# A block list dealt to lanes, and 24 instead of 16 expert blocks woven into the last attention steps

## The chip, the cores and the metric

One core of a Trainium2 chip. The metric is device time in microseconds (us), median of three runs. The engines are TensorE (PE in the profile; its weight loads are PEld), VectorE (DVE), ScalarE (ACT), GpSimd (POOL) and SyncE (SP), which only issues DMAs. Each works through its own queue in order and waits on semaphores.

## What is computed

A gated cross-attention layer, then a gated mixture of experts, on 8192 tokens of 128 numbers, all in float32:

```
x = x + tanh(g_xattn) * attention(layernorm(x), ctx, ctx)      # 128 batches of 64, 16 heads of 8, rotary
logits = xt @ gate_w.T + gate_b                                # xt = layernorm(x), 8192 tokens, 8 experts
top_v, top_i = top_k(logits, 2)
h0 = einsum('td,ehd->eth', xt, w0) + b0                        # hidden 256
h1 = einsum('td,ehd->eth', xt, w1) + b1
out_all = einsum('eth,edh->etd', h0 * silu(h1), w2) + b2
x = x + tanh(g_ffn) * sum of softmax(top_v) * out_all of the two chosen experts
```

## The kernel before

**Attention in steps.** The tokens are 64 tiles of 128. A software pipeline runs one step after another; in step s each stage works on tile s - lag. The lags that matter: SCORE 6, PROB 7, BACK 8, WO 9 (output projection, new x), a normalisation group on GpSimd every second step, XN2 11, GATE 12 (logits), TOP 13, ROUTE 16 and PLACE 17 (every fourth step, for four tiles: counts, places, routing weights), SCATTER 18. The last score is in step 69, the last PROB in step 70, the last scatter in step 81. `steps` writes this order for every engine.

**Scatter and blocks.** GpSimd writes each tile's rows, twice, into `rows_by_expert`: a region for each expert, with a row's weight and its slot in the result beside it (L891, two indirect DMAs a tile, `place_i` says where). The expert work then goes by blocks of 128 rows of one region, 136 in all, in laps of eight. A block j uses slot j % 8 of the rings `rows` (65 KB a slot) and `wall` (one expert's weights, 450 KB a slot). Its stages, each one block step apart: rows turned (L714) and copied by ScalarE (L828), index and weight copied by VectorE (L1218, L1219), hidden matmuls (L742), silu on ScalarE (L836), product on VectorE (L1228), result matmuls (L725), bias (L1237), weighting on ScalarE (L842), and an indirect DMA on GpSimd to `results_by_slot` (L963). The index copy of block j waits until the result scatter of block j - 8 has landed, since it overwrites the ring `home_i` that this DMA reads.

**The list.** Which rows and which expert a block takes is worked out on the chip. In step 61, once 48 tiles are placed, VectorE counts the full blocks of each expert (`count_blocks`, L1032 to L1037) and writes 88 words (`list_words`, L1045 to L1080) in expert order; after the last attention step it writes the words of the other 48 blocks. A word holds the first row, the expert, and one bit: whether the block eight places earlier had another expert. SP sends the words through memory and reads them back; it loads `rows` for each block and `wall` only where the bit is set (L500, L503). The eight blocks of the first lap are always loaded, and so are the first eight of the second list.

**The weave.** `WOVEN` laps of blocks are written into the last steps of the attention: after the step's own work every engine does two block steps. Before, that is the last eight steps, 74 to 81, and 16 block steps (0 to 15). Block step n does the rows of block n, the hidden matmuls of n - 1, the product of n - 2 and the result of n - 3. After the weave come VectorE's second list and a loop over the other laps, and at the end the two results of each token are gathered and added to x (L544, L1268, L979, L549).

## Time and profile before

| | us |
|---|---|
| median of 3 runs (668.02 to 669.76) | 669.59 |
| the profiled execution | 669.49 |
| its span in the trace | 667.1 |
| TensorE busy | 560.1 (84%) |
| VectorE busy | 492.4 (74%) |
| GpSimd busy | 448.3 (67%) |
| ScalarE busy | 444.5 (67%) |

Moved by DMA: 101.84 MB. The execution has four parts: attention to about 374, its drain with the woven blocks to about 436, blocks alone to 623, and the gathering of results to the end. The busy shares are averages over these; each part has its own bound. TensorE's clock has two levels, 1.2 and 2.4 GHz; the column PEclk gives the mean granted share, 1.00 being 2.4. An idle time stands in square brackets behind a row with what ended it; "issue" means that the profile shows nothing that was waited for.

### The profile page before, as it was taken

What the parts mean: (1) busy time and instruction counts of PE and PEld (TensorE: products, weight loads), DVE (VectorE), ACT (ScalarE), POOL (GpSimd) and SP (SyncE); (2) the same over time, 40 slices, a digit from 0 to 9 for tenths busy, and PEclk for the clock granted to TensorE, in tenths of its full rate; (3) what the DMA queues carried; (4) which work ended last, traced back from release to release, by engine and by line L of the source; (5) the groups of instructions that cost most, each with busy time, mean ns of one, the idle gap of its engine ahead of it and who ended that gap; (6) DMA issues with size and microseconds to landing.
All of it is one profiled execution on the core that took longest, in us unless ns stands there. A gap on an engine that the chain in (4) does not pass through costs nothing.

```text
span 667.1 us, 22918 instructions
## 1 busy us (share of the span) xinstructions
PE 560.1 (84%) x6379; PEld 457.8 (69%) x6379; DVE 492.4 (74%) x1895; ACT 444.5 (67%) x1217; POOL 448.3 (67%) x644
## 2 busy tenths in 40 slices
PE   0779999999899999999879669599999999999300
PEld 0456767777577777777656458599899999999200
DVE  6468999999789999999989635656566656655332
ACT  1467888888678888888858647367677766666200
POOL 5533347888768888888767767776566666655465
PEclk9989999999899999999989959999999999999755
DMA  3231212323213223221116318755976799999398
GB/s 101 45 87 53 64 48 67 84 74 90 67 57 80 72 65 100 65 77 57 38 42 212 105 41 265 247 158 91 365 256 207 236 347 324 336 359 355 131 325 313
DMA packets 86012, 101.84 MB, mean 153 GB/s; under 512 B 16627, under 2 KB 66198, under 8 KB 85927
## 3 DMA queue, kind: packets, MB, share of 16 engines
q1 hardware_dynamic: 77223, 83.80, 40.8%
q0 software_dynamic: 8448, 16.93, 7.1%
q8 instruction: 42, 0.69, 0.5%
q14 instruction: 43, 0.35, 0.2%
q10 hardware_dynamic: 256, 0.07, 0.1%
HBM read 92.80 MB, written 25.91 MB: 178 GB/s over the span
## 4 chain that ended last, share of the span: by engine, by line
PE 56%; DMA 12%; SPq 9%; DVE 8%; issue 7%; ACT 3%; POOL 3%; ACTq 1%; DVEq 0%; POOLq 0%
PE ps L742 10%; PE ps L603 8%; PE ps L663 8%; PE ps L589 8%; PE ps L725 6%; DMA rows<-rows_by_expert 5%; PE ps L647 4%; DMA k_bd<-results_by_slot 3%; SPq L439 3%; PE ps L636 3%; SPq L503 2%; DMA results_by_slot<-yw,home_i 2%; PE ps L714 2%; PE ps L683 2%; PE ps L686 2%
## 5 line engine op out<-in xcount | busy, mean ns | idle before, releaser
L963 POOL DMA_INDIRECT results_by_slot<-yw,home_i x136 | 133.6, 982 | 74.7 <-DVE home_i L1218 47.5
L891 POOL DMA_INDIRECT rows_by_expert<-routed,place_i x128 | 126.3, 987 | 36.0 <-issue 33.1
L742 PE MATMUL ps<-rows_t,wall 128*128 128x128 f32 x1088 | 147.6, 280 | 0.0
L742 PEld LDWEIGHTS ps<-rows_t,wall 128*128 128x128 f32 x1088 | 136.1, 197 | 0.1
L1228 DVE SCALAR_TENSOR_TENSOR act_t<-ps,wall,silu 128x128 f32<-128x128 f32 x272 | 82.9, 347 | 69.6 <-ACT silu L836 55.4
L836 ACT ACTIVATE silu<-ps,wall 128x128 f32<-128x128 f32 x272 | 85.2, 364 | 63.6 <-PE ps L742 63.6
L725 PE MATMUL ps<-wall,act_t 128*128 128x128 f32 x544 | 87.1, 283 | 10.1 <-DVE act_t L1228 6.1
L774 ACT COPY probs_t<-ps 128x512 f32<-128x512 f32 x128 | 69.1, 589 | 38.2 <-PE ps L603 37.9
L603 PEld LDWEIGHTS ps<-ident,probs 128*128 128x128 f32 x512 | 55.9, 143 | 54.8 <-issue 30.8
L1118 DVE TENSOR_REDUCE peak<-ps 128x16 f32<-128x1024 f32 x64 | 77.6, 1213 | 5.3 <-PE ps L589 5.2
L589 PE MATMUL ps<-k_bd,q_rot 64*64 64x512 f32 x512 | 71.5, 628 | 11.4 <-DMA k_bd<-k_rot 5.8
L725 PEld LDWEIGHTS ps<-wall,act_t 128*128 128x128 f32 x544 | 72.3, 193 | 12.1 <-DVE act_t L1228 6.7
L663 PE MATMUL ps<-turned,kq_by_dim 128*128 128x256 f32 x256 | 74.1, 413 | 6.0 <-DVE rope_mul L1097 3.8
L1125 DVE TENSOR_TENSOR probs<-ps,peak 128x1024 f32<-128x1024 f32 x64 | 78.4, 1225 | 0.2
L813 ACT ACTIVATE probs<-probs 128x512 f32<-128x512 f32 x128 | 72.8, 617 | 5.0 <-DVE probs L1125 4.9
L603 PE MATMUL ps<-ident,probs 128*128 128x128 f32 x512 | 71.8, 284 | 1.1 <-ACT probs L813 1.0
L842 ACT ACTIVATE yw<-y_sb,weight 128x128 f32<-128x128 f32 x136 | 54.3, 399 | 10.5 <-DVE y_sb L1237 10.4
L663 PEld LDWEIGHTS ps<-turned,kq_by_dim 128*128 128x128 f32 x256 | 44.4, 193 | 16.2 <-DVE rope_mul L1097 4.8
L1097 DVE TENSOR_TENSOR rope_mul<-ps,by_dim 128x512 f32<-128x512 f32 x64 | 44.1, 689 | 12.8 <-PE ps L663 9.2
L778 ACT COPY turned<-ps 128x512 f32<-128x512 f32 x75 | 45.1, 601 | 12.2 <-PE ps L617 8.5
L784 ACT COPY v_bd<-ps 64x128 f32<-64x128 f32 x128 | 34.5, 269 | 21.4 <-PE ps L647 18.8
L714 PE MATMUL ps<-ident,rows 128*128 128x128 f32 x136 | 40.0, 294 | 6.3 <-DMA rows<-rows_by_expert 4.9
(153 smaller groups left out, 1067.9 us busy)
## 6 DMA issues: line engine op xcount, KB each, us to landing
wall<-weights_by_expert SPq DMA_DIRECT2D x136, 450.0 KB
rows<-rows_by_expert SPq DMA_DIRECT2D x136, 65.0 KB
k_bd<-results_by_slot SPq DMA_DIRECT2D x16, 512.0 KB, 5.0
x_sb<-in_x SPq DMA_DIRECT2D x64, 64.0 KB, 2.1
ctx_in<-in_ctx SPq DMA_DIRECT2D x64, 64.0 KB
k_bd<-k_rot SPq DMA_DIRECT2D x256, 16.0 KB
out<-x_sb SPq DMA_DIRECT2D x16, 256.0 KB, 4.4
results_by_slot<-yw,home_i POOLq DMA_INDIRECT x136
```

The lines of the kernel that those rows point to most:

```text
L589: last = nc.tensor.matmul(score_ps[64 * b:64 * b + 64, u, :], q_rot[rows_u, n, 2 * h + b, :], k_bd[rows_u, n, :, P * h + 64 * b:P * h + 64 ...
L603: last = nc.tensor.transpose(pt_ps[:, u, j * P:(j + 1) * P], probs[:, r, u, 2 * j:2 * j + 2, :].rearrange("p h k -> p (h k)"), ident[:])
L663: last = nc.tensor.matmul(proj_ps[:, 256 * turn:256 * turn + 256], w[:, turn, :], turned[:, r:r + 2, src, :], start=True, stop=True)
L725: last = nc.tensor.matmul(ps[:, result_bank(ii, r), 0:D], act_t[:, r, c, :], wall[:, q, 2 * H + c * D:2 * H + (c + 1) * D], start=(c == 0) ...
L742: last = nc.tensor.matmul(ps[:, 2 * r + w, c * P:(c + 1) * P], wall[:, q, w * H + c * P:w * H + (c + 1) * P], rows_t[:, r, :], start=True, ...
L813: nc.scalar.activation(v, v, ACT.Exp, scale=SCALE).then_inc(exp_done, 1)
L836: nc.scalar.activation(silu[:, r, c, :], ps[:, 2 * r + 1, c * P:(c + 1) * P], ACT.Silu, bias=wall[:, (k - HIDDEN) % 8, WALL - 2 + c:WALL - ...
L891: nc.gpsimd.indirect_dma_start(out=rows_dram, out_offset=bass.IndirectOffsetOnAxis(ap=place_i[:, row, slot:slot + 1], axis=0), in_=routed[ ...
L963: nc.gpsimd.indirect_dma_start(out=result_dram, out_offset=bass.IndirectOffsetOnAxis(ap=home_i[:, r, :], axis=0), in_=yw[:, r, :], in_offs ...
L1118: nc.vector.tensor_reduce(peak[:, r], v, AX.X, ALU.max).then_inc(peak_done, 1)
L1125: nc.vector.tensor_tensor(probs[:, r], v, peak[:, r].unsqueeze(3).to_broadcast([P, 2, 8, S]), ALU.subtract).then_inc(shifted, 1)
L1228: last = nc.vector.scalar_tensor_tensor(act_t[:, r, c, :], ps[:, 2 * r, c * P:(c + 1) * P], wall[:, (k - GLU) % 8, WALL - 4 + c:WALL - 3 + c],
```

## The change

Three things.

1. The list is dealt to lanes. Slot l of the ring belongs to expert l: within a list, expert l's blocks fill lane l from its first lap on, as many as there are laps. What an expert has beyond that fills the places that other lanes leave free, in order of lanes; an unused place counts as the lane's own expert. Both lists use this rule. `list_words` is longer for it, and nine small instructions at the start of the kernel work out each place's lap and lane.
2. `WOVEN` is 3 instead of 2.
3. The weave begins in step 70 instead of 74: 24 block steps in the last twelve steps.

```diff
-WOVEN = 2
+WOVEN = 3
...
-        if k >= LAP + SCATTER - 8:
-            for n in range(2 * (k - LAP - SCATTER + 8), 2 * (k - LAP - SCATTER + 9)):
+        if k >= LAP + SCATTER - 12:
+            for n in range(2 * (k - LAP - SCATTER + 12), 2 * (k - LAP - SCATTER + 13)):
                 block_step(n // 8, n % 8)
...
+            nc.vector.tensor_scalar(cell_over[:], cell_marks[:], cell[:, 0:1], None, ALU.is_le).then_inc(lst, 1)
+            dve.wait_ge(lst, 1)
+            nc.vector.tensor_reduce(cell_lap[:, 0:1], cell_over[:], AX.X, ALU.add).then_inc(lst, 1)
...
+                nc.vector.tensor_scalar(own_e[:, 0, :], counts[:], float(laps), None, ALU.min).then_inc(lst, 1)
...
+                nc.vector.tensor_tensor(spill[:, 0, :], counts[:], own_e[:, 0, :], ALU.subtract).then_inc(lst, 1)
+                nc.vector.tensor_scalar(spill[:, 1, :], own_e[:, 0, :], -1.0, float(laps), ALU.mult, ALU.add).then_inc(lst, 1)
...
-                        list_words(count_blocks(0, marks_full, full), full, full, None, 0)
+                        nc.vector.memset(taken[:], 0.0).then_inc(lst, 1)
+                        n = list_words(count_blocks(cells_made + 1, marks_full, full), full, taken, EARLY // 8, 0)
...
-            list_words(n + 6, left, weight_e, taken[:, 0:1], 1)
+            list_words(n + 1, left, taken, (BLOCKS - EARLY) // 8, 1)
```

What this does to the queues, at three places. In these rows, L891 and L963 (after: L911 and L983) are the row scatters and the result scatters.

GpSimd in steps 71 to 76, before:

```order
L891 DMA rows_by_expert<-routed,place_i 66688x130 x4
L907 TENSOR_TENSOR neg_mean<-mv,minus_one 128x4
L909 TENSOR_TENSOR var_eps<-mv,eps 128x4
L911 TENSOR_TENSOR rstd<-var_eps,minus_half 128x4
L914 TENSOR_TENSOR shift<-neg_mean,rstd 128x4
L891 DMA rows_by_expert<-routed,place_i 66688x130 x2
L938 TENSOR_TENSOR odds1<-odds,one 128x4
L940 TENSOR_TENSOR share<-odds1,minus_one 128x4
L942 TENSOR_TENSOR routed<-share,tgate 128x4
L945 TENSOR_TENSOR routed<-routed,odds 128x4
L891 DMA rows_by_expert<-routed,place_i 66688x130 x4
L963 DMA results_by_slot<-yw,home_i 16384x128
```

The same engine from step 71 to the middle of step 73, after:

```order
L911 DMA rows_by_expert<-routed,place_i 66688x130 x2
L983 DMA results_by_slot<-yw,home_i 16384x128
L911 DMA rows_by_expert<-routed,place_i 66688x130 x2
L927 TENSOR_TENSOR neg_mean<-mv,minus_one 128x4
L929 TENSOR_TENSOR var_eps<-mv,eps 128x4
L931 TENSOR_TENSOR rstd<-var_eps,minus_half 128x4
L934 TENSOR_TENSOR shift<-neg_mean,rstd 128x4
L983 DMA results_by_slot<-yw,home_i 16384x128 x2
L911 DMA rows_by_expert<-routed,place_i 66688x130 x2
L958 TENSOR_TENSOR odds1<-odds,one 128x4
```

The first result scatter stands behind the row scatters of step 71 instead of 75, and from then on every step has two of them.

TensorE in step 71 and at the head of step 72, before (o_sb and routed are turned, mixed is turned back, then the output projection and the logits):

```order
L620 MATMUL ps<-ident,o_sb 128x128
L623 MATMUL ps<-ident,routed 128x128
L683 MATMUL ps<-ident,mixed 128x128 x2
L686 MATMUL ps<-wo_gated,turned 128x128
L689 MATMUL ps<-by_row,turned 128x8
L620 MATMUL ps<-ident,o_sb 128x128
```

After:

```order
L636 MATMUL ps<-ident,o_sb 128x128
L639 MATMUL ps<-ident,routed 128x128
L699 MATMUL ps<-ident,mixed 128x128 x2
L702 MATMUL ps<-wo_gated,turned 128x128
L705 MATMUL ps<-by_row,turned 128x8
L730 MATMUL ps<-ident,rows 128x128
L758 MATMUL ps<-rows_t,wall 128x128 x4
L730 MATMUL ps<-ident,rows 128x128
L741 MATMUL ps<-wall,act_t 128x128 x2
L758 MATMUL ps<-rows_t,wall 128x128 x4
L636 MATMUL ps<-ident,o_sb 128x128
```

Between two steps of the attention's drain stand the matmuls of two blocks.

VectorE in step 61, the last rows of the first list and the first of the next step, before:

```order
L1075 SCALAR_TENSOR_TENSOR blk_row<-blk_e,blk_row 128x1 [waits block_list_step]
L1077 SCALAR_TENSOR_TENSOR blk_code<-blk_em,blk_new 128x1
L1080 SCALAR_TENSOR_TENSOR blk_word<-blk_row,blk_code 128x1 [waits block_list_step]
L1097 TENSOR_TENSOR rope_mul<-ps,by_dim 128x512 [waits rope_added,proj_done]
L1118 TENSOR_REDUCE peak<-ps 128x16 [waits score_done]
```

After:

```order
L1151 TENSOR_SCALAR blk_row<-blk_row 128x1
L1152 TENSOR_TENSOR blk_code<-blk_code,blk_new 128x1
L1155 TENSOR_TENSOR blk_word<-blk_row,blk_code 128x1 [waits block_list_step]
L1157 TENSOR_TENSOR taken<-spill,spill_a 128x8
L1160 TENSOR_SCALAR taken<-taken,spill_a 128x8 [waits block_list_step]
L1163 TENSOR_TENSOR taken<-taken,spill 128x8 [waits block_list_step]
L1166 TENSOR_TENSOR taken<-taken,own_e 128x8 [waits block_list_step]
L1184 TENSOR_TENSOR rope_mul<-ps,by_dim 128x512 [waits rope_added,proj_done]
```

The list is 46 rows long in that place instead of 24, and the number of full blocks already taken from each expert is now worked out ahead of the next step's rope multiply.

## Rows read from the trace of the kernel before

**Rows 1.** Windows: stretch and length, busy us per engine, PEclk, DMA share, GB/s.

```profile
60.00:370.00 310.00, 298.37 (x4122) 218.84 (x4121) 293.59 (x1000) 253.74 (x585) 232.76 (x379) 0.98 0.27 78
374.00:391.00 17.00, 7.04 (x72) 4.99 (x71) 6.64 (x47) 6.71 (x14) 12.64 (x21) 0.69 0.10 32
447.00:466.00 19.00, 19.00 (x173) 19.00 (x172) 12.17 (x65) 14.09 (x54) 12.82 (x14) 1.00 0.53 97
540.00:620.00 80.00, 76.38 (x636) 72.80 (x635) 47.45 (x245) 53.21 (x196) 47.39 (x50) 1.00 0.96 335
```

**Rows 2.** Timeline of TensorE: start, us, engine, line, operation, idle time before it.

```profile
451.88 1.06 PE L742 MATMUL ps<-rows_t,wall 128*128 128x128 f32 x8
...
595.47 1.06 PE L742 MATMUL ps<-rows_t,wall 128*128 128x128 f32 x8
596.85 0.32 PE L714 MATMUL ps<-ident,rows 128*128 128x128 f32 x1 [0.33 <-DMA rows<-rows_by_expert]
...
620.12 1.06 PE L742 MATMUL ps<-rows_t,wall 128*128 128x128 f32 x8
```

**Rows 3.** The page's DMA queues: packets, MB, share of 16 engines.

```profile
q1 hardware_dynamic: 77223, 83.80, 40.8%
```

**Rows 4.** Timeline of VectorE: the first list's first row and what follows the list.

```profile
329.91 0.15 DVE L1032 TENSOR_TENSOR fill<-base,bases 128x8 f32<-128x8 f32 x1
...
334.58 0.69 DVE L1097 TENSOR_TENSOR rope_mul<-ps,by_dim 128x512 f32<-128x512 f32 x1
```

**Rows 5.** Timeline of TensorE: the first matmul after each of the two lists.

```profile
335.33 1.21 PE L663 MATMUL ps<-turned,kq_by_dim 128*128 128x256 f32 x4 [3.81 <-DVE rope_mul L1097]
...
431.08 0.71 PE L725 MATMUL ps<-wall,act_t 128*128 128x128 f32 x4 [4.58 <-DVE act_t L1228]
```

**Rows 6.** Timeline of VectorE at the start of the kernel.

```profile
12.53 0.17 DVE L1027 COPY base<-bases 128x8 f32<-128x8 f32 x1
```

**Rows 7.** Timeline of GpSimd from step 70 on.

```profile
377.57 1.03 POOL L891 DMA_INDIRECT rows_by_expert<-routed,place_i  x1 [0.82 <-POOL routed L945]
...
397.20 0.96 POOL L891 DMA_INDIRECT rows_by_expert<-routed,place_i  x1 [1.51 <-issue]
...
401.86 0.99 POOL L963 DMA_INDIRECT results_by_slot<-yw,home_i  x1 [1.17 <-issue]
...
434.09 0.99 POOL L963 DMA_INDIRECT results_by_slot<-yw,home_i  x1 [0.30 <-issue]
...
445.67 0.98 POOL L963 DMA_INDIRECT results_by_slot<-yw,home_i  x1 [0.30 <-issue]
```

**Rows 8.** Timelines: block 19's index copy, block 20's matmuls; landings of L891, 374 to 437.

```profile
438.85 0.15 DVE L1218 CAST home_i<-rows 128x1 int32<-128x1 f32 x1 [2.06 <-PE ps L714]
...
440.29 1.06 PE L742 MATMUL ps<-rows_t,wall 128*128 128x128 f32 x8
...
DMA to landing us min/median/max: 2.3/2.6/5.4
```

**Rows 9.** Timeline of VectorE: the second list's first and last row.

```profile
424.37 0.16 DVE L1032 TENSOR_TENSOR fill<-base,bases 128x8 f32<-128x8 f32 x1
...
429.71 0.16 DVE L1080 SCALAR_TENSOR_TENSOR blk_word<-blk_row,blk_code 128x1 int32<-128x1 f32 x1
```

**Rows 10.** Timeline of TensorE: one woven block at half clock, start to start.

```profile
397.92 0.42 PE L714 MATMUL ps<-ident,rows 128*128 128x128 f32 x1
...
400.69 0.42 PE L714 MATMUL ps<-ident,rows 128*128 128x128 f32 x1
```

**Rows 11.** Timeline of ScalarE: a table switch in step 76.

```profile
401.01 1.28 ACT L818 ACT_TABLE_LOAD   x1
402.31 0.20 ACT L818 ACTIVATE odds<-gap 128x4 f32<-128x4 f32 x1
```

**Rows 12.** Timeline at the end of the blocks: last weighting, last scatter.

```profile
623.22 0.40 ACT L842 ACTIVATE yw<-y_sb,weight 128x128 f32<-128x128 f32 x1 [0.50 <-DVE y_sb L1237]
...
625.09 0.98 POOL L963 DMA_INDIRECT results_by_slot<-yw,home_i  x1 [0.30 <-issue]
```

More of the change, by code:

```diff
@@ L1048, in list_words @@
                     dve.wait_ge(lst, n)
[L1049 to L1055 removed]
+                    src, dst = dst, spill_b if dst is spill_a else spill_a
@@ L1086, in step @@
+                return n
+            cells_made = 9
+            lst_early = cells_made + 45
             def step(ii, k):
```

181 lines of the change are left out of this document (125 added, 56 removed).

## The prediction

> **What bounds the kernel now.** Read the windows first [rows 1]. From 60 to 370 us TensorE is busy 298 of 310 us and VectorE 294: attention is bound by both, so what is put on either stays in the time. From 374 to 391 TensorE works 7 of 17 us and GpSimd 12.6; with the 0.3 us that its queue needs ahead of each indirect DMA, GpSimd is the bound. From 447 to 466 TensorE is full: the blocks run at its pace. From 540 to 620 it is not: the DMA engines are busy 96% of the stretch.
>
> The TensorE timeline prices the difference. The row "L742, x8" is one block's hidden matmuls. Blocks 28 to 135 start at 451.88 and 620.12, 168.2 us for 107 blocks [rows 2]. The undisturbed pace is 1.45 us (57 of the 107 spacings between them are 1.44 or 1.45), 155.1 us in all. The other 13.1 us are late starts such as the one behind 595.47, where the next rows are turned at 596.85 [rows 2] and not 0.9 us later, with "rows" as releaser: a load of 128 x 130 numbers that stands behind weight loads of 128 x 900.
>
> How many weight loads there are the page does not count, since each issue is conditional. I routed the drawn inputs as the reference does: 1401, 1266, 4381, 1471, 3562, 2468, 1370 and 465 rows to the experts, far from equal. A list in expert order then changes a slot's expert 97 times. The bytes agree: 97 x 0.461 = 44.7 MB, with rows 9.1, x, context and keys 12.6, expert weights at the start 3.7, results and output 12.6 and small ones 1.1, makes 83.8; the queue's row says 83.80 [rows 3].
>
> **The change, part by part.** The sum is made against the profiled execution, 669.49 us (span 667.1 and 2.4 around it), 0.1 below the median.
>
> Weight loads. By the new rule the same counts give 14 loads in the first list and 15 in the second: 29 for 97, 31.3 MB less. Outside the first lap, 97 - 8 loads cost 13.1 to 13.4 us, some 0.15 each, but only because they follow one another; loads one by one are hidden (the pace of 447 to 466 has GB/s to spare at 97 [rows 1]). The eight forced loads at the first lap of the second list do follow one another: 8 x 0.15 = 1.2. Gain **-12.0**; bounds 0 (if something else makes the late starts) and -13.4.
>
> First list, on VectorE in step 61. Before it is 24 rows, 329.91 to 334.58, of which two wide ones take 1.4; the other 22 take 3.25, 0.148 each [rows 4]. Now there are 46 rows, 22 more: +3.3. TensorE waited 3.81 us for the rope multiply behind it [rows 5], so nothing hides it, and the key DMAs that SP queues behind the list's words move by nearly as much. **+3.2**, bounds 1.5 and 4.5.
>
> Lane constants: nine new rows between the base copy at 12.53 [rows 6] and the first statistics, which follow it at once, where ScalarE and TensorE have nothing yet: 9 x 0.148, **+1.3**, bounds 0 and 1.8. Two more iotas on GpSimd end long before 12.53: nothing.
>
> The weave. Blocks 0 to 7 move from steps 74 to 77 into 70 to 73, and 16 to 23 join steps 78 to 81. GpSimd decides what that is worth. From 377.57, the first row scatter of step 70, to 445.67, the result scatter of block 20, its queue holds 24 row scatters, two norm groups, two share groups and the results of blocks 0 to 19 [rows 7]. After the change it holds exactly the same work before block 20's scatter, in another order. Only two gaps exceed its usual 0.3 us: 1.51 and 1.17 [rows 7], 2.1 us too much, because the blocks were not yet there; with blocks from step 70 on they close, and block 20's scatter starts at 443.6. TensorE hangs on these scatters: block 11's, at 434.09 [rows 7], let the index copy of block 19 go at 438.85 (the row names turned rows as releaser, but the scatter's landing is what ended then), and block 20's matmuls followed 1.4 later [rows 8], 6.2 from scatter j - 9 to block j. A landing took 4.7 there, among weight loads; row scatters landed in 2.6 in the median [rows 8]. Block 19's scatter at 442.3 thus lets block 28 go between 446.4 and 448.5.
>
> The second list now follows on VectorE after block step 23 instead of 15. It had 29 rows from 424.37 to 429.87 [rows 9] and TensorE lost 4.58 us [rows 5]; with 42 rows it is 13 x 0.148 = 1.9 longer, 7.4. What hides it is GpSimd's backlog: block step 23 waits for block 14's scatter, 12 scatters ahead of block 20's, 12 x 1.29 (blocks 11 to 20 [rows 7]) = 15.5 before 443.6, at 428.1; landed at 430.7, the block step's own work done at 431.7, the list at 439.1. TensorE then needs five blocks to reach block 28, 7.25, and one of them at half clock as after the earlier gap (2.77 instead of 1.45 [rows 10], +1.3): 447.7, within the other pair. So block 28 comes at 447.7 instead of 451.88: **-4.2**. Bounds: -5.5 (the earlier of the pair) and +13 (below). If the backlog were gone, the list would cost its full 7.4.
>
> ScalarE: the silu table is now loaded first in step 70, so the exp of step 72 needs a switch and a switch back, as in step 76 before: two loads more, 1.28 each, the next activation 0.02 behind [rows 11]. GpSimd's queue covers 2.6 us there: 0.
> The Trainium skill speaks against this: "ScalarE: Activation LUTs", What ACT_TABLE_LOAD costs, puts a drain of about 1.38 us on each switch besides the load. The row shows none: load at 401.01, exp at 402.31. By the page the first block's result would come 1.4 us later, where GpSimd has no slack, and the sum would be 658.2 and not 656.8.
>
> The end. GpSimd issues its last scatter at 625.09, while the last weighting on ScalarE ended at 623.62 [rows 12], for it had fallen behind in the late stalls. Without them the last scatter starts right behind: **-1.0**, bounds 0 and -1.3. The 40 us of gathering after it do not change.
>
> Sum: -12.0 + 3.2 + 1.3 - 4.2 - 1.0 = -12.7, so **656.8 us**.
>
> **Rivals.**
> *The weave brings nothing* (0 for -4.2): the drain of steps 70 to 76 is a chain through GpSimd, ScalarE and TensorE, and blocks in these in-order queues push it back by what they gain. For it: TensorE worked 7 of 17 us there [rows 1], so it waits on a chain. Against: GpSimd's queue was full. 661.0 us; chance 0.18.
>
> *Half clock, slower.* The granted clock was 0.69 from 374 to 391 [rows 1], and a block took 2.77 us at 1.2 GHz against 1.45 at 2.4 [rows 10]. If TensorE stays at half clock through the woven steps, 24 x 2.77 = 66.5 and some 9 us of attention work (7.04 [rows 1] and three small steps) bring block 23 to 378 + 75.5 = 453.5. GpSimd has then no backlog, so the list's remaining 6 us stand bare, and block 28 comes at 453.5 + 6 + 5.5 = 465, 13 us later than before: 656.8 + 4.2 + 13 = 674.0 us. It decides when block 28 is more than 10.5 us late, that is when more than about nine tenths of the woven blocks run at half clock. Against: two blocks in each 5.1 us fill TensorE to 57%, and a slow TensorE is a busy one, after which it rose at 400.9. Chance 0.06.
> The Trainium skill, "TensorE: Matmul & The Clock Gate", Part 1, says that half clock is the default and activity lifts it; the clock's fall with TensorE busy 7 of 17 us agrees, and it speaks for this rival if the woven steps stay as sparse.
>
> *The loads aren't what delays the late blocks* (or the new list saves few of them): result scatters and row loads alone do it. 656.8 + 12 = 668.8 us. Against: 496 to 520 us has the same scatters and 1.45 spacings throughout. Chance 0.05.
>
> *The lists cost nothing*: VectorE's slack before 372 takes up the 4.5 us. 652.3 us. Against: 294 of 310 busy [rows 1]. Chance 0.11.
>
> **How the numbers follow.** The forecast, 653.5 to 659.5, has 0.60. The range reaches over the hidden lists and over the weave that brings nothing: 651 to 663, leaving out the half clock, the loads that don't matter and the tails. A measurement tells 0.3% (2 us) from no change. Faster: 0.60 + 0.18 + 0.11 = 0.89; same 0.05; slower 0.06.
>
> **What would show it.** Steps: about 52 MB on queue q1 instead of 83.8; L758 spacings of 1.45 us nearly everywhere after block 28, the whole from 28 to 135 near 156 us; first list 7.9 us long and TensorE's wait behind it near 7; block 0's first statistics 1.3 us later; GpSimd without gaps from step 70 until block 20; block 28 about 0.3 us later than 451.88 in absolute time (4.5 late, 4.2 won); five table loads after step 70. Wrong would be: late blocks still over 1.5 us apart, granted clock of half through the woven steps, or a second list that leaves TensorE idle over 8 us.

## The result, and the profile after

| | before | after |
|---|---|---|
| median of 8 runs, us | 669.55 (668.02 to 670.06) | 665.07 (661.76 to 667.21) |
| ratio | | 0.9925, 95% interval 0.991 to 0.9941 |
| profiled execution / its span | 669.49 / 667.1 | 663.77 / 662.0 |

The kernel became faster by 4.5 us. The forecast was 656.8 us, a gain of 12.7, with a range of 651 to 663: the direction is right, the size is wrong by more than half of it, and the time lies outside the range. The changed kernel was measured again later, without any edit, as after_again: there the ratio was 0.9873 (0.9838 to 0.9908), a gain of 8.5 us. That would lie inside the range (6.5 to 18.5 us of gain), so part of the miss belongs to the measurement.

Cut the two profiled executions at the same places, and the miss has an address.

| stretch | before | after | measured | forecast |
|---|---|---|---|---|
| start to the first row scatter of step 70 | 377.57 | 379.61 | +2.0 | +4.5 (lists, constants) |
| from there to block 28 | 74.31 | 71.55 | -2.8 | -4.2 (weave) |
| block 28 to block 135 | 168.24 | 160.76 | -7.5 | -12.0 (loads) |
| block 135 to the end of the span | 46.98 | 50.08 | +3.1 | -1.0 (end) |
| outside the span | 2.4 | 1.8 | -0.6 | 0 |
| sum | | | -5.7 | -12.7 |

The windows of the kernel after (columns as in [rows 1]; two of the stretches are cut otherwise):

```profile
374.00:391.00 17.00, 12.90 (x132) 10.97 (x132) 9.14 (x62) 13.76 (x31) 11.88 (x17) 1.00 0.15 43
447.00:466.00 19.00, 19.00 (x173) 19.00 (x173) 12.32 (x65) 13.89 (x52) 14.18 (x15) 1.00 0.50 135
466.00:496.00 30.00, 27.48 (x231) 27.15 (x230) 16.83 (x89) 18.80 (x70) 16.82 (x19) 0.94 0.41 99
540.00:610.00 70.00, 69.47 (x619) 69.00 (x618) 45.19 (x239) 50.60 (x190) 45.92 (x48) 1.00 0.57 174
```

From 540 to 610 TensorE is now full, and the DMA share is 0.57 instead of 0.96: that part went as forecast. TensorE works 12.9 us of the first window instead of 7.0, at full clock instead of 0.69. The surprise is the third window: 2.5 idle us and a clock of 0.94, where the DMA engines are far from busy. The lower clock stands in one place, right behind the idle time:

```profile
481.00:486.00 5.00, 4.96 (x30) 4.94 (x31) 1.46 (x8) 2.08 (x8) 0.81 (x1) 0.66 0.27 71
```

The moved bytes, page of the kernel after, agree with 29 loads (83.80 in [rows 3], 31.3 less):

```profile
q1 hardware_dynamic: 67431, 52.46, 28.4%
```

TensorE after, blocks 28, 46, 47, 48 and 135:

```profile
451.16 1.06 PE L758 MATMUL ps<-rows_t,wall 128*128 128x128 f32 x8
...
477.46 1.06 PE L758 MATMUL ps<-rows_t,wall 128*128 128x128 f32 x8
481.04 0.47 PE L730 MATMUL ps<-ident,rows 128*128 128x128 f32 x1 [2.52 <-DMA rows<-rows_by_expert]
482.26 1.91 PE L758 MATMUL ps<-rows_t,wall 128*128 128x128 f32 x8
484.71 0.50 PE L758 MATMUL ps<-rows_t,wall 128*128 128x128 f32 x3
...
611.92 1.06 PE L758 MATMUL ps<-rows_t,wall 128*128 128x128 f32 x8
```

Over the pace of 1.45 us the blocks 28 to 60 lose 4.54 us, 61 to 95 lose 1.21, and 96 to 135 lose nothing (-0.14); before it was 3.40, 2.48 and 7.21. The forecast had 0, 1.2 and 0. Of the 4.54, blocks 47 and 48 hold 4.35 (477.46 to 484.71 is 7.25 us for two blocks), so nearly the whole shortfall of the third stretch is one place. TensorE waited 2.5 us there; the rest is mostly the half clock behind the wait, where a block's hidden matmuls took 1.91 us instead of 1.06. SyncE there, after:

```profile
473.89 0.33 SPq L485 DMA_DIRECT2D block_words<-blk_word  x1
475.01 0.34 SPq L516 DMA_DIRECT2D rows<-rows_by_expert  x1
```

The chain of waits goes through the second of these:

```profile
475.01 5.85 DMA rows<-rows_by_expert
480.87 0.17 issue
```

A row load that stands right behind the store of the second list's words landed in 5.85 us. The same pair stood in the trace before, and I had read past it. SyncE and TensorE, before, with the hidden matmuls of blocks 38 and 41:

```profile
461.31 0.33 SPq L469 DMA_DIRECT2D block_words<-blk_word  x1
462.43 0.34 SPq L500 DMA_DIRECT2D rows<-rows_by_expert  x1
...
466.38 1.06 PE L742 MATMUL ps<-rows_t,wall 128*128 128x128 f32 x8
468.65 0.32 PE L714 MATMUL ps<-ident,rows 128*128 128x128 f32 x1 [1.22 <-DMA rows<-rows_by_expert]
...
473.17 1.06 PE L742 MATMUL ps<-rows_t,wall 128*128 128x128 f32 x8
```

Before, these three blocks took 6.79 us, 2.4 over the pace. SyncE's lead, the time from the issue of the row load to the moment at which TensorE would turn these rows at the pace, was 4.9 us there (issued at 462.43, wanted at 467.3), after only 3.4 (475.01 and 478.4). The end, GpSimd after, with ScalarE's last weighting:

```profile
611.53 0.97 POOL L983 DMA_INDIRECT results_by_slot<-yw,home_i  x1 [0.48 <-DVE home_i L1307]
615.56 0.97 POOL L983 DMA_INDIRECT results_by_slot<-yw,home_i  x1 [3.06 <-ACT yw L858]
...
619.38 0.97 POOL L983 DMA_INDIRECT results_by_slot<-yw,home_i  x1 [0.30 <-issue]
```

```profile
615.02 0.40 ACT L858 ACTIVATE yw<-y_sb,weight 128x128 f32<-128x128 f32 x1 [0.50 <-DVE y_sb L1326]
```

ScalarE's last weighting ended at 615.42, so all four results were ready, and the last scatter went only at 619.38. The profile puts the stall of 3.06 us at block 132 down to a weighting, but the same stall stood in the trace before with nothing to wait for, and I had not seen it either. There it fell on block 124, and by block 131 GpSimd had caught up all of it: that scatter starts 0.84 us behind its weighting (618.86), as the scatters ahead of the stall do. GpSimd's scatter of block 124, then ScalarE's weighting and GpSimd's scatter of block 131, before:

```profile
610.62 0.98 POOL L963 DMA_INDIRECT results_by_slot<-yw,home_i  x1 [3.05 <-issue]
...
618.46 0.40 ACT L842 ACTIVATE yw<-y_sb,weight 128x128 f32<-128x128 f32 x1
...
619.70 0.98 POOL L963 DMA_INDIRECT results_by_slot<-yw,home_i  x1 [0.41 <-DVE home_i L1218]
```

The rest, in the order of the forecast's list. VectorE after, at the start, around the first list and around the second:

```profile
12.54 0.23 DVE L1049 TENSOR_SCALAR cell_over<-cell_marks,cell 128x16 f32<-128x16 f32 x1
...
13.93 0.29 DVE L1193 BATCH_NORM_STATS2 stats<-x_sb 128x6 f32<-128x128 f32 x1
...
329.25 0.16 DVE L1068 TENSOR_TENSOR fill<-base,bases 128x8 f32<-128x8 f32 x1
...
337.22 0.69 DVE L1184 TENSOR_TENSOR rope_mul<-ps,by_dim 128x512 f32<-128x512 f32 x1
...
434.42 0.16 DVE L1068 TENSOR_TENSOR fill<-base,bases 128x8 f32<-128x8 f32 x1
...
441.66 0.16 DVE L1155 TENSOR_TENSOR blk_word<-blk_row,blk_code 128x1 int32<-128x1 f32 x1
```

TensorE's waits behind the two lists ([rows 5] before), and its half-clock block behind the second:

```profile
337.96 2.07 PE L679 MATMUL ps<-turned,kq_by_dim 128*128 128x256 f32 x4 [6.92 <-DVE rope_mul L1184]
...
443.02 1.22 PE L741 MATMUL ps<-wall,act_t 128*128 128x128 f32 x4 [6.47 <-DVE act_t L1317]
444.03 1.91 PE L758 MATMUL ps<-rows_t,wall 128*128 128x128 f32 x8
...
446.80 1.06 PE L758 MATMUL ps<-rows_t,wall 128*128 128x128 f32 x8
```

GpSimd in the woven steps ([rows 7] before): the first row scatter of step 70, the two gaps over its usual 0.3 us, and block 20's scatter:

```profile
379.61 1.03 POOL L911 DMA_INDIRECT rows_by_expert<-routed,place_i  x1 [0.82 <-POOL routed L965]
...
387.74 1.00 POOL L983 DMA_INDIRECT results_by_slot<-yw,home_i  x1 [1.07 <-issue]
...
397.03 0.97 POOL L911 DMA_INDIRECT rows_by_expert<-routed,place_i  x1 [0.92 <-issue]
...
446.69 0.99 POOL L983 DMA_INDIRECT results_by_slot<-yw,home_i  x1 [0.30 <-issue]
```

### The profile page after: what moved, and what is told of

Its sections match the earlier page's. It is cut to its first block, busy times and chain, and to the rows that moved or that the text cites. A ratio compares the mean times of both kernels' runs of the same rounds, so it can differ in the third digit from the quotient of the medians.

```text
span 662.0 us, 22912 instructions
## 1 busy us (share of the span) xinstructions
PE 549.8 (83%) x6379; PEld 452.9 (68%) x6379; DVE 495.8 (75%) x1939; ACT 445.5 (67%) x1219; POOL 448.7 (68%) x646
## 4 chain that ended last, share of the span: by engine, by line
PE 55%; DVE 11%; issue 10%; SPq 7%; DMA 7%; POOL 5%; ACT 3%; ACTq 1%; DVEq 0%; POOLq 0%
PE ps L758 13%; PE ps L741 7%; PE ps L619 7%; PE ps L679 7%; PE ps L605 6%; PE ps L663 4%; DMA k_bd<-results_by_slot 3%; SPq L455 3%; PE ps L652 2%; DVE peak L1205 2%; PE ps L730 2%; DMA rows<-rows_by_expert 2%; POOL rows_by_expert L911 2%; PE ps L699 1%; PE ps L702 1%
## 5 line engine op out<-in xcount | busy, mean ns | idle before, releaser
L983 POOL DMA_INDIRECT results_by_slot<-yw,home_i x136 | 132.9, 977 | 69.1 <-DVE home_i L1307 43.8
L911 POOL DMA_INDIRECT rows_by_expert<-routed,place_i x128 | 126.6, 989 | 34.5 <-issue 31.6
L741 PEld LDWEIGHTS ps<-wall,act_t 128*128 128x128 f32 x544 | 73.8, 197 | 15.1 <-DVE act_t L1317 7.9
L679 PE MATMUL ps<-turned,kq_by_dim 128*128 128x256 f32 x256 | 74.9, 416 | 9.1 <-DVE rope_mul L1184 6.9
L605 PE MATMUL ps<-k_bd,q_rot 64*64 64x512 f32 x512 | 69.7, 613 | 11.0 <-DMA k_bd<-k_rot 5.1
L663 PE MATMUL ps<-probs_t,v_bd 128*32 128x64 f32 x2048 | 42.6, 222 | 0.4
```

The source lines that it names most:

```text
L605: last = nc.tensor.matmul(score_ps[64 * b:64 * b + 64, u, :], q_rot[rows_u, n, 2 * h + b, :], k_bd[rows_u, n, :, P * h + 64 * b:P * h + 64 ...
L679: last = nc.tensor.matmul(proj_ps[:, 256 * turn:256 * turn + 256], w[:, turn, :], turned[:, r:r + 2, src, :], start=True, stop=True)
L741: last = nc.tensor.matmul(ps[:, result_bank(ii, r), 0:D], act_t[:, r, c, :], wall[:, q, 2 * H + c * D:2 * H + (c + 1) * D], start=(c == 0) ...
L911: nc.gpsimd.indirect_dma_start(out=rows_dram, out_offset=bass.IndirectOffsetOnAxis(ap=place_i[:, row, slot:slot + 1], axis=0), in_=routed[ ...
L983: nc.gpsimd.indirect_dma_start(out=result_dram, out_offset=bass.IndirectOffsetOnAxis(ap=home_i[:, r, :], axis=0), in_=yw[:, r, :], in_offs ...
```

## The experiments

My theory was now: the loads' term is right but for the words' store, whose price depends on SyncE's lead, which the weave shortened; and the weave costs at the end what it wins ahead of block 28, since GpSimd's stall moves nearer to the end. Rivals: the loads are simply worth less; the lane list makes the end longer.

The 18 runs ran later, in five groups on five chips. The kernel before was slower in four of them (medians 672.88, 671.91, 671.45, 671.48 and, in the last, 669.13), so times are compared by ratio, and mechanisms by stretches of the traces. The kernel before has a trace only from the first measurement, so a stretch set against it can be off by what the executions differ in anyway. In the table "70" is the first row scatter of step 70, "28" and "135" the hidden matmuls of these blocks.

| run | ratio (95%) | 70 at | 70 to 28 | 28 to 135 | 135 to end |
|---|---|---|---|---|---|
| lanes_only | 0.9902 (0.987-0.9934) | 380.5 | 74.2 | 160.0 | 47.3 |
| weave_only | 0.9986 (0.9965-1.0006) | 379.0 | 70.4 | 172.7 | 49.6 |
| pads_in_gap | 0.9863 (0.983-0.9897) | 381.8 | 73.0 | 157.1 | 49.4 |
| pool_peeled | 0.9885 (0.9852-0.9918) | 383.1 | 72.2 | 160.4 | 50.0 |
| pads_words_gap | 0.9842 (0.9803-0.9881) | 382.0 | 75.0 | 157.4 | 49.4 |
| lanes_pads | 0.9849 (0.9811-0.9888) | 379.9 | 75.3 | 155.9 | 48.1 |
| no_reloads | 0.9836 (0.9785-0.9887) | 376.0 | 72.3 | 160.5 | 48.1 |
| pool_tail | 0.9874 (0.9823-0.9925) | 383.9 | 72.1 | 158.7 | 49.7 |
| after_again | 0.9873 (0.9838-0.9908) | 380.5 | 72.1 | 158.1 | 49.2 |
| pool_memset | 0.9892 (0.9852-0.9931) | 381.6 | 72.3 | 160.4 | 49.9 |
| words_by_act | 0.9898 (0.9865-0.9932) | 381.1 | 72.1 | 158.3 | 49.4 |
| lanes_pads_memset | 0.9881 (0.9844-0.9917) | 379.6 | 75.9 | 156.3 | 47.6 |
| words_twice | 0.9922 (0.9897-0.9947) | 382.5 | 71.4 | 162.3 | 49.9 |
| pool_extra | one execution | 384.0 | 72.2 | 159.2 | 53.5 |
| pool_pow | 0.9897 (0.9863-0.9931) | 384.7 | 72.5 | 158.2 | 49.7 |
| lanes_pads_pow | 0.9864 (0.983-0.9898) | 380.2 | 74.9 | 156.6 | 47.9 |
| pool_extra_ind | one execution | 381.1 | 72.5 | 160.1 | 53.9 |
| pool_one_direct | 0.9961 (0.9941-0.9981) | 380.2 | 73.5 | 157.3 | 53.9 |

**The two halves of the change.** lanes_only takes the new weave back, weave_only takes the new list back:

```diff
-WOVEN = 3
+WOVEN = 2
-        if k >= LAP + SCATTER - 12:
+        if k >= LAP + SCATTER - 8:
```

> The changed kernel with the weave of before: WOVEN 2, block steps in the last eight attention steps; the lane list stays. The forecast's own terms give 669.5 - 12.0 (loads) + 4.5 (lists) - 1.0 (end) = 661.0 us. What the two traces suggest now is: lists +2.0 and not +4.5 (the first row scatter of step 70 came 2.0 us later), 28 to 135 near 157.5 us (107 x 1.45 = 155.1, 1.2 in the second list's first lap, and some 1.3 where the list's words are stored, since the pad stores then stand a lap earlier and SyncE is further ahead), last hidden matmuls to the end 46 to 47 us: 669.5 + 2.0 - 10.7 - 0.5 = 660.3 us. Rival: the loads themselves are worth only 8.9 us (159.3 from 28 to 135 whatever the weave is): 662.1 us. Rival: the 3 us longer end comes from the lane list and not from the weave: end 50 us, 663.5 us.

> The kernel before with the new weave alone: WOVEN 3, 24 block steps in the last twelve attention steps, the list in expert order with its 97 weight loads. The forecast said that the weave wins 4.2 us: 665.3 us. Theory now: block 28 comes 1.3 us earlier than 451.88 in the span (450.6), but the pad stores and the store of the list's words reach SyncE with less lead (some 3 us lost near 477 to 485), and a stall of 3 us on GpSimd falls on block 132, four scatters from the end, instead of block 124, so that the end from block 135's hidden matmuls is 50 us and not 47. In sum 669.5 - 1.3 + 3 + 3 = 674 us: the weave by itself makes the kernel slower. If the end stays at 47 the stall isn't tied to the weave.

lanes_only won 6.6 us (0.98% of 672.9), between the 0.75% and the 1.27% of the whole change in its two measurements: its end is 47.3 us, so the longer end belongs to the weave and that rival is out. Its blocks took 160.0 us and not the 157.5 that I expected: blocks 31 and 39 were late, each 1.8 us over the pace, which is as much as the rival of the smaller worth had expected (159.3). Both stand behind stores of SyncE's: block 39 behind the words, block 31 behind four pad stores (454.02 to 455.96), after which the next row load was issued at 456.74 and TensorE waited 1.4 us for it. weave_only won 0.9 us, not distinguishable from nothing; I had expected it slower. Its trace shows the three parts as expected (4 us earlier from 70 to 28, block 47 late by 3.6 us and in all 4.5 us more from 28 to 135, end 49.6), but the time did not follow: added up they made 674 us of 669.5, and measured were 671.6 of 672.9. Which stretch of the kernel before was longer on that chip isn't known, since there is no trace of it from there.

**The loads alone.** In the kernel before:

```diff
-                nc.vector.tensor_tensor(blk_new[:], blk_new[:], lap_first[:], ALU.max).then_inc(lst, 1)
+                nc.vector.tensor_tensor(blk_new[:], lap_first[:], lap_first[:], ALU.max).then_inc(lst, 1)
```

> The kernel before, with the bit for a new expert set for the first lap of each list alone: 16 weight loads instead of 97 and no other edit. It leaves out the loads of other experts' weights, so blocks work with the weights that their slot happens to hold. It measures the term of the loads alone. Forecast: all late starts but 1.2 us go, 28 to 135 156.3 us, 13 us in all with the end, ratio 0.981. Theory now: the late starts behind the words' store (39 to 41: 3.2 us over the pace in the trace before) and those of the second list's first lap stay: 28 to 135 near 159.5, ratio 0.986. Rival: loads are not what delays the late blocks: 168, ratio 1.00.

With 16 loads the blocks took 160.5 us, 7.8 less than before, as the new list did with 29. That is what leaving the loads out is worth in this stretch; 5.3 us over the pace stay. Of these, 4.0 stand at blocks 39 to 41, behind the words' store, where before it was 2.4: the lead is 4.2 us here and the wait 2.0. Everywhere else the loads cost 9.4 us (10.7 late microseconds before, 1.3 here). The ratio, 0.9836 (0.9785 to 0.9887), is 11.0 us for the whole kernel, with an interval from 7.6 to 14.4 that holds both the forecast's 13 and my 9.4; the other stretches differ by no more than executions do. SyncE, then TensorE's blocks 38 to 40:

```profile
458.35 0.33 SPq L469 DMA_DIRECT2D block_words<-blk_word  x1
459.47 0.34 SPq L500 DMA_DIRECT2D rows<-rows_by_expert  x1
```

```profile
462.75 1.06 PE L742 MATMUL ps<-rows_t,wall 128*128 128x128 f32 x8
465.77 0.32 PE L714 MATMUL ps<-ident,rows 128*128 128x128 f32 x1 [1.97 <-issue]
466.52 1.45 PE L742 MATMUL ps<-rows_t,wall 128*128 128x128 f32 x8
468.84 1.83 PE L742 MATMUL ps<-rows_t,wall 128*128 128x128 f32 x8
```

**SyncE's lead and the words' store.** pads_in_gap issues both groups of pad stores where SyncE waits anyway; pads_words_gap stores the words there as well, and lanes_pads does both with 16 woven blocks:

```diff
                     sp.dma_start(rows[:, k, :], rows_dram[bass.ds(code[k] // 16, P), :]).then_inc(r_in[k], 16)
+                    if isinstance(lap, int) and lap == WOVEN and k == 5:
+                        sp.wait_ge(pad_ready, 1)
+                        load_pads(0)
+                        load_pads(4)
+                        send_words(1, EARLY, BLOCKS - EARLY)      # not in pads_in_gap
```

> The changed kernel with one edit in SyncE's order: both groups of four pad stores are issued between the row load and the weight load of block 29, where SyncE otherwise waits from 435.6 to 443.6 us for the second list to end. Theory: the loss of some 4.3 us at 477 to 485 (row load of block 48 issued 3.4 us ahead of its need, landing in 5.9) exists because two groups of pad stores cost SyncE some 2.9 us each where it gains only 0.28 us on TensorE per block. With them out of the way the load is issued 5 us or more ahead and the loss is at most 1.2: 28 to 135 falls from 159.3 to 156.5, and the time from 665.1 to about 662. Rival: the lead does not matter, the landing behind the words' store is what is late (it then waits for SyncE whatever its lead): no change, 665.

> As pads_in_gap, and SyncE also stores the second list's words there, right behind the pad stores, instead of two laps later. In every profile so far the first row load behind that store lands some 6 us after its issue (475.01 to 481.04 after; 462.43 to 468.65 before) where others take 2.3 to 2.6. Theory: the words' store itself delays the row loads behind it; in the gap TensorE stands still anyway, so the late block near 48 vanishes: 28 to 135 from 157.1 (pads_in_gap) to 155.7, ratio to before 0.984. Rival: the late block comes from something else at that time (registers read, the other queues): it stays at 3.0 us for block 47, 157.1, ratio 0.986.

> lanes_only (lane list, old weave of 16 blocks in eight steps) with the pad stores and the words' store moved into the list's gap in the same way, between the row and the weight load of block 21. Theory: 28 to 135 falls from 160.0 to 155.9, the end stays at 47.2 (GpSimd's stall at block 124 is taken up), first scatter of step 70 to block 28 stays at 74.2: 4 us less than lanes_only, ratio 0.984, the same as pads_words_gap within 0.003, so that the new weave is worth nothing even with SyncE out of the way. Rival: the weave is worth its 2.4 us ahead of block 28: ratio 0.988.

The pad stores now take nothing from the lead (SyncE, pads_in_gap: 4.88 us of stores where it stood idle before the weight load at 446.44):

```profile
438.90 4.88 SPq L534 DMA_DIRECT2D rows_by_expert<-pad_rows  x8
446.44 0.11 SPq L523 DMA_DIRECT2D wall<-weights_by_expert  x1
...
476.07 0.34 SPq L516 DMA_DIRECT2D rows<-rows_by_expert  x1
482.37 0.15 DVE L1308 CAST home_i<-rows 128x1 int32<-128x1 f32 x1 [2.28 <-DMA results_by_slot<-yw,home_i]
482.58 0.32 PE L731 MATMUL ps<-ident,rows 128*128 128x128 f32 x1 [0.64 <-DMA rows<-rows_by_expert]
```

The lead behind the store was 5.7 us, and a row load under way for 6.3 us cost TensorE a wait of 0.6, where one of 5.85 us cost 2.5 in the kernel after: in this sense the lead matters. The stretch does not show it. 28 to 135 took 157.1 us, and the nine traces with the changed order of SyncE (words_twice aside) spread from 157.3 (pool_one_direct) to 160.8. VectorE too waited there, 2.3 us for a result scatter that was issued 0.3 us ahead of the words' store, so that with a better lead another transfer holds the blocks.

The spread has a reason of its own. In five of the nine, TensorE waited 0.6 to 1.4 us ahead of block 47, its clock stayed at 1.00, and blocks 45 to 50 lost 1.8 to 2.5 us (after_again 2.5). In three, the kernel after among them, it waited 2.5 to 3.0 us, the granted clock over the 5 us behind was 0.66, and they lost 4.3 to 4.7. The ninth, pool_extra_ind, had lost 4.0 us at blocks 38 to 40, behind a result scatter that stood behind its five further DMAs, and lost 0.5 here.

pads_words_gap missed: 157.4, and a block late by 2.5 us all the same, now number 28, which waited for a result scatter issued 2.6 us behind the store. pads_in_gap has the same pad stores there and no late block 28, and blocks 45 to 50 of pads_words_gap are in pace, with SyncE's register reads still in their old place: the late block moves with the words' store. Only in lanes_pads did the store find a place that cost little: 155.9 us, where 155.15 is the pace, though from 70 to 28 it took 1.1 us more than lanes_only. pads_words_gap and lanes_pads have the best ratios of the kernels that compute the full result, 0.984 and 0.985, with intervals that take in after_again's.

words_by_act has pads_in_gap's order of pad stores and pool_memset's memset (see below), and stores the words on ScalarE's queue; words_twice doubles the store in the changed kernel:

```diff
+            lap(WOVEN, 3)
+            act.wait_ge(list_ready, 2)
+            nc.scalar.dma_start(words_dram[EARLY:BLOCKS, :], blk_word[0:BLOCKS - EARLY, 1:2]).then_inc(words_in, 16)
...
             send_words(1, EARLY, BLOCKS - EARLY)
+            sp.dma_start(twin_dram[EARLY:BLOCKS, :], blk_word[0:BLOCKS - EARLY, 1:2]).then_inc(twin_in, 16)
```

> pads_in_gap and the memset of pool_memset, and the second list's words stored by ScalarE's DMA queue in its block step 26, instead of by SyncE. In each trace the first row load that SyncE issues behind the words' store (48 rows of one number) lands some 6 us after its issue. Theory: the row loads queue behind that store in SyncE's own DMA queue, so with another queue the late block at 47 is gone: 28 to 135 155.9, end 47, ratio 0.980. Rival: the store holds up loads of every queue (memory or the DMA engines): a block is late still, some 1.5 to 4 us, ratio 0.984.

> The changed kernel with the store of the second list's words (48 rows of one number) issued twice, one behind the other, the second to memory of its own. A dose of the suspected cause of the late block 47. With one store, the transfer that was issued next to it landed some 7 us after the store: row load at 480.9 for a store at 473.9 (after), row load at 468.6 for a store at 461.3 (before), result scatter at 456.8 for a store by ScalarE at 449.4 (words_by_act). Theory: the store itself occupies a DMA engine for that time; two of them hold the next transfers for twice as long, so the late block 47 is 3 to 5 us later still: 28 to 135 from 160.0 (mean of four traces of the changed order) to 163.5 to 165, and the time 3 to 5 us more. Rival: the delay has another cause that only comes at the same time (values read into registers, the next lap's loads): 28 to 135 stays between 158 and 161.

The rival won, though the ratio, 0.9898, reached neither expectation: on ScalarE's queue the store holds up others as well, here a result scatter that GpSimd issued 0.1 us behind it, whose landing VectorE waited for:

```profile
449.40 0.34 ACTq L869 DMA_DIRECT2D block_words<-blk_word  x1
449.49 0.97 POOL L991 DMA_INDIRECT results_by_slot<-yw,home_i  x1 [0.30 <-issue]
456.88 0.15 DVE L1319 CAST home_i<-rows 128x1 int32<-128x1 f32 x1 [3.01 <-DMA results_by_slot<-yw,home_i]
```

The Trainium skill, "DMA: Bandwidth & Descriptors", Issuing engines are not separate DMA queues, says that DMAs from several engines run on the same DMA engines and that issuing elsewhere saves only issue time; this trace agrees, with 7.4 us from the store to the scatter's landing. From the store's issue to the landing of the transfer that was waited for it is 7.0 us after (473.89 to 480.87), 7.2 before, 7.4 in words_by_act; over all traces in which the row load behind the store was waited for it is 5.6 to 7.5 (6.0 in after_again), and 9.1 in weave_only, among its 97 weight loads. The doubled store did not double it: the row load landed 7.7 us behind the first store and 7.4 behind the second (from 476.98 to 484.4). 28 to 135 took 162.3 us, 3.1 over the mean of 159.2, which is below the 163.5 to 165 of the theory and above the 158 to 161 of the rival, and the ratio was 0.9922: later blocks were held too (2.8 and 2.3 us apart), at half clock. So the late block follows the place of the store, at 28, 30, 39 and 47 and on two queues, but how its delay grows with the number of stores is not shown, and why a store of 48 numbers holds up others at all stays open.

**GpSimd's stall.** Seven kernels alter GpSimd's code alone. pool_peeled writes the first lap of its block loop out, pool_tail the last; the others write the first lap out and add, at the place of the dots:

```diff
-            block_steps(pool, lap)
+            lap(WOVEN, 8)
+            ...
+            with pool.Fori(WOVEN + 1, BLOCKS // 8) as ii:
+                lap(ii, 8)
+            lap(BLOCKS // 8, BLOCK_DRAIN)
```

> The changed kernel with GpSimd's first lap of the block loop written out, so that its loop runs 13 laps instead of 14; no instruction that works is added or taken away. Before, GpSimd stalled 3.05 us with nothing to wait for at the last scatter of the fourteenth lap of its loop (block 124, with a fifteenth lap to come); after, again at the last scatter of the fourteenth lap (block 132), four scatters from the end. Theory: the stall belongs to the fourteenth lap. With 13 laps there is none, the end from block 135's hidden matmuls is 47 us and not 50.1, and the time falls by 3 us to 662. Rival: the stall belongs to the place where the loop is left and the code behind it is fetched: same stall at block 132, 665. Rival: it goes by a count of instructions since the start: same block or one or two away, 665.

> The changed kernel with the last full lap of GpSimd's block loop written out behind the loop (blocks 125 to 132), so that its loop ends a lap earlier. The 3.05 us stall came at block 124 in both kernels with 16 woven blocks (one lap before the loop is left) and at block 132 in all four with 24 (where the loop is left), also with the first lap written out. Theory: it is tied to GpSimd's loop code or its end: it moves (to block 124 or away) and the end shrinks from 50 to 47 us, 3 us less than the changed kernel, ratio 0.988. Rival: it goes by what was executed before and not by the code's form: it stays at block 132, ratio 0.9925.

> The changed kernel with GpSimd's first lap of the block loop written out and one memset of a column of 128 numbers behind it, on GpSimd. In all ten traces so far GpSimd's 3.05 us stall comes when it has issued exactly 129 indirect DMAs since its last compute instruction (the odds group of step 76), whether 16 or 24 blocks are woven and however its loop is written. Theory: a run of 129 indirect DMAs with no compute instruction between is what it needs; the memset breaks the run at the end of lap 3, only 107 scatters follow, and the stall is gone: the end is 46.5 to 47 us instead of 49.7, ratio to before 0.988. Rival: it goes by the DMAs since the last row scatter or by any other count, and a compute instruction has nothing to do with it: stall at block 132 as before, ratio as after_again.

> As pool_memset, but with a power of 128 x 4 numbers on GpSimd in place of the memset: the operation of its share group, a tensor operation as the last one ahead of the 129 DMAs is. pool_memset showed that a memset does not take the stall away. Theory: a tensor operation does, since the count runs from one: no stall, end 46.5 to 47 us instead of 49.7, ratio 0.985. Rival: nothing short of the attention's own work resets it (or the count starts from something else at that place, as the last row scatters): stall at block 132 as before, ratio 0.988 as the changed kernel on the last chip.

> The changed kernel with GpSimd's first lap of the block loop written out and four more DMAs on GpSimd behind it (128 x 130 numbers each, to memory of their own). Theory: GpSimd's 3.05 us stall goes by the number of DMAs that it has issued since its last tensor operation (129 in all 14 traces): it moves four blocks forward, from block 132 to 128. Rival: it is tied to the number of result scatters or to the block: it stays at 132. The time itself is no matter here: four DMAs of 1.3 us cost some of it at lap 3.

> As pool_extra, but with five more indirect DMAs on GpSimd instead of four direct ones (to rows of their own memory, nearly all out of bounds). With four direct DMAs there the 3.05 us stall was gone altogether. Theory: the stall comes at the 130th indirect DMA of an unbroken run of them: with five more ones it moves five blocks forward, from block 132 to 127, in the middle of a lap. Rival: it is tied to the result scatters, the block or the loop's lap end: it stays at 132. The time is no matter here.

> As pool_extra with one direct DMA on GpSimd instead of four. Theory: a direct DMA breaks the run of indirect ones, as a memset and a power did not: no stall at block 132, the last scatter 5 us behind the last hidden matmuls instead of 7.5. pool_extra's span was 6.4 us longer behind the last store (8.7 us from the last store's issue to the end where the others have 2.3), so the time is not better for it: ratio 0.993. Rival: four DMAs of any kind only shift the stall by their number past the last scatter or before it: with one it comes at block 131.

The first four left it at block 132, 3.06 us each: no form of the loop, no memset and no power of 128 x 4 moves it. The last three took it away, with four direct DMAs, five indirect ones or a single direct one. My theory of a count of 129 DMAs had expected a shift to block 128 or 127, and fell. pool_one_direct was expected to have no stall and had none, but its reason, that a direct DMA breaks the run of indirect ones, is not needed: five indirect ones did the same. What they do show is the price. Last weighting and last scatter in pool_extra, then GpSimd and SyncE in pool_one_direct, last block's scatter and last stores:

```profile
618.50 0.40 ACT L860 ACTIVATE yw<-y_sb,weight 128x128 f32<-128x128 f32 x1 [0.50 <-DVE y_sb L1333]
...
620.35 0.97 POOL L985 DMA_INDIRECT results_by_slot<-yw,home_i  x1 [0.30 <-issue]
```

```profile
616.15 0.97 POOL L985 DMA_INDIRECT results_by_slot<-yw,home_i  x1 [0.30 <-issue]
...
649.92 6.41 SPq L567 DMA_DIRECT2D out<-x_sb  x4
```

Without the stall the last scatter is issued 5.1 us behind block 135 (611.07) instead of 7.5: 2.4 us less, and 5.0 behind in the other two. The kernel before, with its stall at block 124, also has 5.0 (620.12 and 625.09). Yet all three have 8.7 us from the last store's issue to the end of the span (649.92 + 6.41 to 665.0) where the kernel after has 2.3 (659.68 to 662.0), so the repair costs more than the stall (ratio 0.9961, where 0.993 was expected). What either of the two is stays open.

**The rest.** after_again, lanes_pads_memset and lanes_pads_pow had these expectations:

> The changed kernel, unaltered, beside the others on one chip and for a second trace. From its first traces: ratio to before 0.9925 (0.991 to 0.9941). Stretches: first scatter of step 70 between 379.6 and 383.9, from there to block 28 72 us (71.6 to 72.2 in the kernels with the same order there), 28 to 135 160.5 us with a late block at 47, end 50 us with GpSimd's stall of 3.05 us at block 132.

> lanes_pads (16 woven blocks, pad and words' stores in the list's gap) with the memset behind GpSimd's first lap. Theory: its stall at block 124 left some 1.2 us in the end (48.1 us against 46.9 if it weren't there), so ratio 0.983 against 0.9849 of lanes_pads. Beside words_by_act it says what the new weave is worth when nothing else is in its way: 2.4 us ahead of block 28, so words_by_act should be 1.5 to 2.5 us faster. If both are equal, the weave is worth nothing.

> lanes_pads (lane list, 16 woven blocks, pad and words' stores in the list's gap) with the power behind GpSimd's first lap. If the stall goes, the end is 46.9 instead of 48.1, and this is the fastest: ratio 0.983. If it doesn't, it is lanes_pads again: 0.985 to 0.988.

after_again came out better than its first measurement, its blocks 28 to 135 in 158.1 us instead of 160.5; the two others kept their stall at block 124 and stayed at lanes_pads' level. On one chip after_again, words_by_act and lanes_pads_memset had 0.9873, 0.9898 and 0.9881: no difference that the intervals show. So were pads_words_gap and lanes_pads on another, 0.9842 and 0.9849. 24 woven blocks are not shown to be worth more than 16, with SyncE out of the way or not. In stretches: 72.1 us from 70 to 28 in the mean of the 13 traces with 24 woven blocks (without pads_words_gap) against 74.3 before, and 49.7 at the end in the 11 of all 14 that stall, against 47.0. None of these kernels is shown to be faster than the changed one.

## Why the prediction was wrong

- **Weight loads, -12.0: the step that failed.** The number of loads (29 for 97), the bytes (-31.3 MB) and the mechanism hold: blocks 96 to 135 run at 1.45 us throughout, and the second list's first lap cost 1.21 us where 1.2 was forecast. Wrong was "outside the first lap, 97 - 8 loads cost 13.1 to 13.4 us": of these 13.1 late microseconds 2.4 stood at blocks 39 to 41, right behind the words' store and with "rows" as releaser like the others. The new list won 7.5 us in this stretch: 9.4 outside that place (10.7 late microseconds to 1.3), less 1.9 by which the place itself grew, from 2.4 to 4.3. no_reloads, with hardly any loads left, won 7.8. In after_again the stretch won 10.1 instead of 7.5, since its clock stayed up behind the store; there the end is the larger miss. The rival "the loads aren't what delays the late blocks" was too coarse to catch it: it gave all or nothing.
- **What was moved past.** The prediction followed the moved steps through the other queues, but priced no wait of SyncE's. With WOVEN at 3 the pad stores and the words come a lap of blocks later. In the pair, SyncE was then 3.4 us ahead instead of 4.9, TensorE waited 2.5 us instead of 1.2, and the half clock behind the longer wait (0.66 from 481 to 486) made 4.3 us of it (before: 2.4). That the lead is the cause is argued for the pair, not shown alone: pads_in_gap's wait was short with a lead of 5.7, but weave_only still had 4.9 and waited 2.9 us, since its row load took 7.8 us to land, and after_again, with a lead of 3.7, lost 2.5 us at full clock.
- **The end, -1.0: it was +3.1.** I read the last scatter's lag of 1.47 us behind the last weighting as the debt of the late blocks. There was no debt: pool_extra, without late blocks near the end and without a stall, has 1.46 (618.90 and 620.35), so nothing could be won. A stall of 3.05 us, which GpSimd had caught up before the end, moved with eight more woven blocks from block 124 to 132, too near the end for that: the last scatter came 7.5 us behind block 135 instead of 5.0, which is 2.5 of the 3.1; the other 0.6 lie in the gathering.
- **The weave, -4.2: -2.8 in the pair, -2.2 in the mean.** GpSimd's two gaps did not close; they became 1.07 and 0.92 us at the first woven results, so block 20's scatter came 67.1 us behind step 70's first instead of 66.0 (68.1 before). The second list then ended at 441.8, 62.2 us behind that scatter where the forecast had 61.5, and block 28 followed 9.3 us later instead of 8.6. With the longer end nothing is left. The rival "the weave brings nothing" (0.18) named the sum, not the reason. Half clock did not come: 1.00 from 374 to 391, and one half-clock block behind each long wait.
- **Lists and constants, +4.5: right.** The list grew from 4.67 to 7.97 us (3.3), TensorE's wait to 6.92, the constants took 1.4 (12.54 to 13.93). The pair shows only +2.0 at step 70, but the same instructions arrived there between 379.6 and 384.7 in the 17 traces with the lane list, mean 381.5, against 377.5 in three without: +4.0.
- **Tables.** Five loads as forecast; the next activation again stood 0.02 us behind its load (387.87, 1.28 and 389.17), so no drain is seen here either. The Trainium skill, "ScalarE: Activation LUTs", What ACT_TABLE_LOAD costs, has a drain of about 1.38 us on each switch; the measurement decides. The second list took 7.4 us as forecast, and TensorE's wait was 6.5.
- **Block 28** came 0.7 us earlier than before, not 0.3 later. Two errors cancelled in part: step 70 came 2.5 us earlier than forecast, and the weave won 1.4 less.

## What to carry to other kernels

Group late starts by what stands ahead of them in the queue, not by the releaser's name: the weight loads explained some 10 of 13.1 us, and the words' store behind the rest had the same name. Look through each queue for a wait with no releaser, find what its place depends on, and ask what it will fall on when work moves past it. A queue that issues ahead has a lead in microseconds; every extra store spends it. Moving the stores into a gap gives the lead back, but what a store does to the landings of others moves with it, as pads_words_gap's block 28 shows. Look also at the clock behind a wait: here 2.5 us of waiting cost 4.3.

## What the runs showed of the hardware

- Beside a store of 48 rows of one number, transfers of SyncE's and GpSimd's queues landed 5.6 to 7.5 us after its issue (9.1 in weave_only; 9.6 in pads_words_gap, for a scatter issued 2.6 us behind it), whether it was on SyncE's or ScalarE's queue. Row scatters of the same trace before landed in 2.3 to 2.6 us (least and median, 374 to 437 us); a row load's landing without a store beside it is not in the traces.
- Behind waits of 2.5 to 3.2 us ahead of block 47 (five traces) TensorE's granted clock was 0.5 to 0.7 over 5 us, and the block's hidden matmuls took 1.91 us; behind waits of 0.6 to 1.4 us it was 1.00 (six traces), and they took 1.06.
- GpSimd stalls 3.05 us, with nothing to wait for, at the 130th indirect DMA after its last tensor operation of the attention, in all 17 traces without further DMAs of its own, and in none of three with them; those end 6.4 us later behind their last store.
- The same instructions reach step 70 up to 5 us apart (379.6 to 384.7) in different executions, and the gain of the same change was 0.75% in one measurement and 1.3% in another. A stretch of one pair of traces tells no difference of 2 us.
